# Taking the last two chunks of a two-layer network's final feed-forward layer one at a time instead of as a pair

## The chip, the cores and the metric

The kernel runs on one core of one Trainium2 chip. The metric is the time of one execution on the device in microseconds. All data are float32 in memory; only the recurrent products are split into float16 parts.

## What is computed

The input x has 16 sequences of 128 time steps and 128 features, and a condition of 16 x 128. Two residual layers follow each other. The first is a conditioned attention and a feed-forward part. The second begins with a plain recurrence (an RNN) whose output feeds a complex linear scan, added to x, and ends with

```python
def step(H, xs):                       # GRU, 128 time steps
    xz, xr, xh = xs
    Z = sigmoid(xz + H @ Whz.T + bhz)
    R = sigmoid(xr + H @ Whr.T + bhr)
    H_tilda = tanh(xh + R * H @ Whh.T + bhh)
    H_new = Z * H + (1.0 - Z) * H_tilda
    return H_new, H_new @ Whq.T + bhq   # Y
s = Y @ Win + bin_                      # 64 features
h = relu(s[..., None] * W1 + b1)        # 64 x 16
g = einsum('btmh,mh->btm', h, W2) + b2
x = x + g @ Wout + bout
```

The last four lines are the "last layer" of this document. The 16 inner units are laid out as 8 (NK) pairs: the 128 partitions hold 64 features twice, so that eight relus and eight multiply-adds over 128 partitions give g.

## The kernel before, in words

The 128 time steps are cut into 16 chunks (NCH) of 8 time steps (CT); a chunk of one feature row is 128 columns (CH = 8 steps x 16 sequences). The second layer runs as a software pipeline of ticks k. In tick k the RNN works on chunk k, the scan's front on k - 1, its matrices on k - 2, the GRU on chunk k - 3 and the query projection w_q on chunk k - 4. `run_ticks` (L1448) calls `tick` on each engine; it writes out nine ticks, loops over ten in pairs and writes out the rest, up to k = 20. The GRU's last tick is therefore k = 18. A tick has 8 steps j, one per time step of the recurrences. In each step PE does four small matmuls for each of the three gates (L664 to L668), ACT applies the gate functions (L942 to L962), and DVE forms the products and the new state with two scans (L1371 to L1377, L1412, L1414) and its low part (L1416). Every engine runs its queue in the order written, so work of other parts of the network is put by hand into the gaps of a step: PE has one gap before the candidate gate's matmuls and one behind them, ACT has one between the gate functions and one at the end of the step, DVE has one before the scan and one behind hg_lo.

The last layer works on pairs of chunks: pair p is chunks 2p and 2p + 1, and LAST = 7. Its order for one pair is: w_q matmul by chunk (L779), query copy y_g by chunk (L984), two w_in matmuls (`inner_in`, L695), one copy s_ff of 256 columns (L996), eight relus of 256 columns (L1003), eight sums of 256 columns (`inner_sum`, L1324 for the first, L1328 for the rest; the last writes g_s), two w_y matmuls (`inner_out`, L705), two results of 128 columns added into x_all (`result`, L1335). `inner_in` waits on q_x, so that results that are still to be read are not disturbed. The sums of a pair are spread over two ticks by SUM_SLOT. A float32 matmul shows as two records (x2).

Pair 7 has its second chunk from the GRU only at the end of tick 18, so that ticks 19 and 20 hold nothing but the last layer for pairs 6 and 7: w_q of chunk 15, w_in, s_ff, relus and sums of pair 7, and the branches `pair == LAST` that do w_y and the results of pairs 6 and 7. SyncE stores a pair of chunks (128 KB) whenever its two results are there, in a loop over eight pairs whose addresses come from the loop's register (L276); it waits for all stores at the end. Its stores of v to memory in the first layer (L264, 64 KB) have fixed addresses.

Of the kernel before, what the change touches and what calls it, by code (L numbers as in the profile page):

```python
# [11 lines left out]
ALU = mybir.AluOpType  # L12
# [36 lines left out]
def build(nc, d, out):  # L49

    with ExitStack() as ctx:
        def sb(name, shape, dt=F32):
            return ctx.enter_context(nc.sbuf_tensor(name, shape, dt))

        def sem(name):
# [130 lines left out]
        g_t = sb("g_t", [128, 2 * CH])  # L186
        g_s = sb("g_s", [128, 2 * CH])


# [27 lines left out]
            "y_pe", "y_cp", "i_mm", "i_cp", "q_re", "q_mm", "q_x", "o_mm", "g_acc", "stored"))  # L217

        def v_blocks(queue, par, landed):

            for e in range(8):
                queue.dma_start(v_c[16 * e:16 * e + 16, par, :, :],  # L222
                                v_dram[par][:, 16 * e:16 * e + 16].rearrange("(o k) x -> k o x", o=CT)).then_inc(landed, 16)

        block = ctx.enter_context(nc.Block())

        @block.sync
        def _(sp):
# [44 lines left out]

            with sp.Fori(0, NCH // 2) as p:
                sp.wait_ge(q_x, 2 * p + 2)
                sp.dma_start(out[:, bass.ds(p * 2 * CH, 2 * CH)],  # L276
                             x_all[:, bass.ds(p * 2 * CH, 2 * CH)]).then_inc(stored, 16)
            sp.wait_ge(stored, 16 * (NCH // 2))

        LAST = NCH // 2 - 1  # L280
        W_LOADS, U_LOADS, ATT_LOADS, FF_LOADS, V_LOADS, L1_LOADS = 16 * 1, 16 * 2, 16 * 5, 16 * 3, 16 * 2, 16 * 18
# [140 lines left out]
        def _(pe):  # L422
# [277 lines left out]
            def inner_out(pair, half):  # L700

                at = slice(CH * half, CH * half + CH)
                if half == 0:
                    pe.wait_ge(g_acc, NK * pair + NK)
                mm = pe.matmul(bank[7][:, at], w_y[:, :], g_s[:, at], start=True, stop=True)  # L705
                if half == 1:
                    mm.then_inc(q_mm, 1)

            def tick(k, par, rnn, front, scan, gru, y_, ffn, pair):
                c1, c2, c3, c4 = k - 1, k - 2, k - 3, k - 4  # L710
                odd = 1 - par
                for j in range(CT):
# [24 lines left out]
                    if ffn and par == 1 and j == 2:  # L737
# [5 lines left out]
                        inner_in(pair, 0)  # L743
                    if ffn and par == 0 and j == 2 and not (isinstance(pair, int) and pair in (0, LAST)):
                        pe.wait_ge(i_cp, pair + 1)
                        inner_out(pair - 1, 0)
                    if ffn and par == 1 and j == 3:
                        pe.wait_ge(y_cp, c4 + 1)
                        inner_in(pair, 1)
                    if ffn and par == 0 and j == 3 and not (isinstance(pair, int) and pair in (0, LAST)):  # L750
                        inner_out(pair - 1, 1)
                    if scan and j == 4:

                        for w in range(3):
                            bias(gate(w, par), w)
# [39 lines left out]
                    if scan and j == 6:  # L795
                        gate_x(1, par, c2)
                    if ffn and j == 7 and isinstance(pair, int) and pair == LAST:

                        done = LAST - par
                        pe.wait_ge(i_cp, LAST + 1)  # L800
                        pe.wait_ge(q_x, 2 * done)
                        for half in range(2):
                            inner_out(done, half)
                    if j == 7 and rnn is True and not (isinstance(k, int) and k == NCH - 1):
# [6 lines left out]
            rnn_in(0, 0)  # L811
            run_ticks(pe, tick)


        @block.scalar
        def _(act):
# [110 lines left out]
            def square_step(c1, i):  # L927

                act.wait_ge(a_y, (RSQRT_STEPS + 1) * c1 + i + 1)
                act.activation(rsq_t[:, :, :], rsq[:, :, :], ACT.Square).then_inc(a_yy, 1)  # L930

            def tick(k, par, rnn, front, scan, gru, y_, ffn, pair):
                c1, c2, c3, c4 = k - 1, k - 2, k - 3, k - 4
                odd = 1 - par
                for j in range(CT):
# [19 lines left out]
                    if front and j == 5:  # L955

                        act.wait_ge(a_xc, c1 + 1)
                        act.activation(xc[:, odd, 0, 1:CT + 1, :], xc[:, odd, 2, 1:CT + 1, :], ACT.Copy,
                                       scale=-1.0).then_inc(a_xn, 1)
                    if gru:  # L960
                        act.wait_ge(g_cmm, n + 1)
                        act.activation(add[:, :, 0], gate(2, odd)[:, cols], ACT.Tanh).then_inc(g_hs, 1)  # L962
# [31 lines left out]
                    if ffn and par == 1 and j == 3:  # L994
# [3 lines left out]
                        act.wait_ge(i_cp, pair + 1)  # L998
                    if ffn and j in RELU_AT[par]:
                        kk = RELU_AT[par][j]  # L1000
                        if not (isinstance(pair, int) and pair == 0):
                            act.wait_ge(g_acc, NK * pair - NK + kk + 1)
                        act.activation(relu[:, kk, :], s_ff[:, :], ACT.Relu, bias=b1[:, kk:kk + 1],  # L1003
                                       scale=w1[:, kk:kk + 1]).then_inc(q_re, 1)

            run_ticks(act, tick)


        @block.vector
        def _(dve):  # L1010
# [320 lines left out]
            def result(pair, half):  # L1331

                dve.wait_ge(q_mm, pair + 1)
                at = bass.ds(pair * 2 * CH + half * CH, CH)
                dve.scalar_tensor_tensor(x_all[:, at], bank[7][:, CH * half:CH * half + CH], b_y[:, 0:1],  # L1335
                                         x_all[:, at], ALU.add, ALU.add).then_inc(q_x, 1)

            def rnn_rest(k, par, j):

                dve.wait_ge(r_h16, CT * k + j + 1)  # L1340
                dve.tensor_tensor(r_lo[:, :], h_rnn[:, par, j, :], r_hi[:, :], ALU.subtract).then_inc(r_low, 1)  # L1341
# [20 lines left out]
            def tick(k, par, rnn, front, scan, gru, y_, ffn, pair):  # L1362
                c1, c2, c3, c4 = k - 1, k - 2, k - 3, k - 4
                odd = 1 - par
                for j in range(CT):
# [23 lines left out]
                    if front and j == 4:  # L1389
                        scan_root(c1)  # L1390
                    if ffn and (j, 0) in SUM_SLOT:
                        ffn_sums(par, pair, SUM_SLOT[j, 0])
                    if gru and rnn:
                        dve.wait_ge(g_zhs, n + 1)
# [29 lines left out]
                    if front and j == 5:  # L1424
                        a_inverse(c1, 1)
                    if ffn and (j, 1) in SUM_SLOT:
                        ffn_sums(par, pair, SUM_SLOT[j, 1])
                    if ffn and j == 7 and isinstance(pair, int) and pair == LAST:

                        if par == 0:  # L1430
                            inner_sum(LAST, NK - 1)
                        result(LAST - par, 0)
                        result(LAST - par, 1)

            run_ticks(dve, tick)


# [10 lines left out]
def run_ticks(eng, tick):  # L1448

    def one(k):
        tick(k, k % 2, k < NCH, 1 <= k <= NCH, 2 <= k <= NCH + 1, 3 <= k <= NCH + 2, 4 <= k <= NCH + 3,
             5 <= k <= NCH + 4, (k - 5) // 2)

    for k in range(9):
        one(k)
    with eng.Fori(2, NCH // 2 - 3) as i:
        tick(2 * i + 5, 1, True, True, True, True, True, True, i)
        tick(2 * i + 6, 0, True, True, True, True, True, True, i)  # L1460
    for k in range(NCH - 1, NCH + 5):
        one(k)
# [61 lines left out]
```

## Time and profile before

| what | us |
|---|---|
| median of three runs | 465.76 |
| lowest and highest | 463.39, 469.06 |
| the profiled execution's own time | 469.38 |
| its span, first to last instruction | 467.6 |

The profile is of one execution. PE is TensorE's matmul queue, PEld its weight loads, DVE is VectorE, ACT ScalarE, POOL GpSimd, SP SyncE; a q behind a name is the engine's sequencer. Times are microseconds from the span's start. "L705" is a line of the kernel. The granted clock is given as a share of TensorE's full speed.

### The profile page before, as it was taken

How to read it: one execution, taken by the hardware profiler on the slowest of the kernel's cores; microseconds unless marked ns; L12 is line 12 of the kernel's file. 1: busy time of each engine (PE TensorE's matmuls, PEld its weight loads, DVE VectorE, ACT ScalarE, POOL GpSimd, SP SyncE). 2: the span in 40 equal slices, each digit the busy share in tenths (PEclk: the TensorE clock that was granted, in tenths of full speed). 3: DMA queues.
4: the chain of work that ended last, by engine and by line, in shares of the span. 5: the costliest groups of instructions: out<-in, count | busy, mean ns of one | idle time of the engine just before them, and what ended most of it. 6: DMA issues, size and time to landing. Idle time of an engine off the chain costs nothing.

```text
span 467.6 us, 13150 instructions
## 1 busy us (share of the span) xinstructions
PE 396.0 (85%) x4294; PEld 311.1 (67%) x4294; DVE 325.0 (70%) x1548; ACT 242.7 (52%) x1200; POOL 194.2 (42%) x498
## 2 busy tenths in 40 slices
PE   4769987989689997999899899999999999888652
PEld 3557766766344456787788788788788788676432
DVE  4476888585222457677787888888888888785664
ACT  2433433433315565556666666666666666543343
POOL 3335667577400344523633623623633632633000
PEclk9578999899989997555555555555555555555555
DMA  7411111011100000000000000000000000000000
GB/s 208 98 15 20 19 24 22 14 25 25 17 0 1 0 2 2 1 1 2 2 1 3 1 2 15 2 3 11 0 0 11 0 0 13 4 1 11 2 0 34
DMA packets 26997, 7.16 MB, mean 15 GB/s; under 512 B 21208, under 2 KB 26272, under 8 KB 26944
## 3 DMA queue, kind: packets, MB, share of 16 engines
q1 hardware_dynamic: 25072, 6.16, 5.9%
q8 instruction: 28, 0.46, 0.4%
q10 hardware_dynamic: 1872, 0.34, 0.4%
q14 instruction: 25, 0.20, 0.1%
HBM read 4.38 MB, written 2.10 MB: 14 GB/s over the span
## 4 chain that ended last, share of the span: by engine, by line
PE 50%; DVE 26%; issue 8%; ACT 7%; DMA 5%; SPq 3%; ACTq 1%; POOL 0%; DVEq 0%
PE psum L687 9%; PE psum L667 6%; PE psum L658 4%; PE psum L677 4%; PE psum L601 3%; SPq L222 3%; DMA v_dram<-kv 3%; DVE rh_hi L1371 2%; ACT g_r L942 2%; DVE hg_lo L1416 2%; DVE hg_hi L1412 2%; PE psum L695 2%; DVE rh_lo L1375 2%; PE psum L668 2%; PE psum L705 2%
## 5 line engine op out<-in xcount | busy, mean ns | idle before, releaser
L381 POOL TENSOR_TENSOR fac_a<-root,inv_a 128x64 f32<-128x64 f32 x16 | 5.1, 321 | 139.2 <-DVE inv_a L1316 139.2
L664 PE MATMUL psum<-hg_hi,w_lo 128*128 128x16 f16 x254 | 47.4, 191 | 7.8 <-DVE hg_hi L1412 7.1
L942 ACT ACTIVATE g_r<-psum 128x16 f32<-128x16 f32 x128 | 23.6, 185 | 57.8 <-PE psum L668 57.1
L321 POOL TENSOR_TENSOR kbd<-kv,kmask 128x1024 f32<-128x1024 f32 x16 | 32.8, 2049 | 43.8 <-issue 15.1
L962 ACT ACTIVATE add<-psum 128x16 f32<-128x16 f32 x128 | 23.7, 185 | 44.6 <-PE psum L668 41.8
L664 PEld LDWEIGHTS psum<-hg_hi,w_lo 128*128 128x128 f16 x254 | 33.0, 130 | 20.4 <-DVE hg_hi L1412 18.8
L667 PE MATMUL psum<-hg_lo,w_lo 128*128 128x16 f16 x254 | 38.2, 184 | 7.8 <-DVE hg_lo L1416 2.5
L1371 DVE TENSOR_TENSOR rh_hi<-g_r,hg 128x16 f16<-128x16 f32 x127 | 22.8, 180 | 30.0 <-ACT g_r L942 27.9
L665 PE MATMUL psum<-hg_hi,w_hi 128*128 128x16 f16 x254 | 43.1, 174 | 0.0
L951 ACT ACTIVATE h_rnn<-psum,b_rnn 128x16 f32<-128x16 f32 x128 | 35.7, 279 | 12.0 <-PE psum L668 11.9
L1412 DVE TENSOR_TENSOR_SCAN hg_hi<-keep,add 128x32 f16<-128x32 f32 x128 | 29.1, 227 | 17.5 <-ACT add L962 13.7
L367 POOL TENSOR_TENSOR m<-a,s_w 128x32 f32<-128x32 f32 x128 | 34.6, 270 | 10.0
L658 PE MATMUL psum<-x_all,w_gx 128*128 128x128 f32 (+1 forms) x96 | 36.3, 480 | 1.5 <-DVE x_all L1388 0.6
L1003 ACT ACTIVATE relu<-s_ff,b,w 128x256 f32<-128x256 f32 x64 | 37.2, 591 | 0.0
L1341 DVE TENSOR_TENSOR r_lo<-h_rnn,r_hi 128x16 f16<-128x16 f32 x128 | 23.1, 181 | 19.8 <-ACT r_hi L952 19.1
L952 ACT ACTIVATE r_hi<-psum,b_rnn 128x16 f16<-128x16 f32 x128 | 36.7, 286 | 0.0
L334 POOL TENSOR_TENSOR vbd<-v_c,vmask 128x1024 f32<-128x1024 f32 x16 | 31.5, 1972 | 11.9 <-issue 4.5
L370 POOL TENSOR_TENSOR s_hist<-m 128x16 f32<-128x16 f32 x128 | 32.0, 250 | 10.0
L667 PEld LDWEIGHTS psum<-hg_lo,w_lo 128*128 128x128 f16 x254 | 26.4, 104 | 14.6 <-DVE hg_lo L1416 13.0
L668 PE MATMUL psum<-hg_lo,w_hi 128*128 128x16 f16 x254 | 35.7, 174 | 0.0
L664 PE MATMUL psum<-rh_hi,w_lo 128*128 128x16 f16 x128 | 26.7, 208 | 10.2 <-DVE rh_hi L1371 10.2
L687 PE MATMUL psum<-s_hist,g_out 128*128 128x64 f32 x128 | 34.1, 420 | 0.0
(215 smaller groups left out, 1387.6 us busy)
## 6 DMA issues: line engine op xcount, KB each, us to landing
v_c<-v_dram SPq DMA_DIRECT2D x120, 8.0 KB, 1.8
out_t<-x_all SPq DMA_DIRECT2D x8, 128.0 KB, 1.9
v_dram<-kv SPq DMA_DIRECT2D x15, 64.0 KB, 1.6
x_all<-in_x SPq DMA_DIRECT2D x3, 256.0 KB, 4.9
w_ff<-in_w_ff SPq DMA_DIRECT2D x1, 512.0 KB, 7.3
w_rec<-in_w_rec SPq DMA_DIRECT2D x1, 256.0 KB, 6.4
w_qkv<-in_w_qkv SPq DMA_DIRECT2D x1, 192.0 KB, 2.7
x_all<-in_x SPq DMA_DIRECT2D x1, 192.0 KB, 4.2
```

The lines of the kernel that those rows point to most:

```text
L367: pool.tensor_tensor(m3[:, at, :, 0:2], a4[:, at, :].rearrange("p b (c k) -> p b c k", c=2), bc(s_w[:, :, :], 2, 2), ALU.mult).then_inc(s_ ...
L658: pe.matmul(gate(w, par), w_gx[:, w, :], x_all[:, bass.ds(c * CH, CH)], start=False, stop=False, skip_group_check=True)
L664: pe.matmul(ps, w_lo[:, w, :], hi, start=False, stop=False, skip_group_check=True)
L665: pe.matmul(ps, w_hi[:, w, :], hi, start=False, stop=False, skip_group_check=True)
L667: pe.matmul(ps, w_lo[:, w, :], lo, start=False, stop=False, skip_group_check=True)
L668: pe.matmul(ps, w_hi[:, w, :], lo, start=False, stop=True, skip_group_check=True).then_inc(done, 1)
L687: mm = pe.matmul(ps, g_out[:, h, w, :], state, start=(w == 2 and h == 0), stop=(w == 1), skip_group_check=True)
L942: act.activation(g_r[:, :], gate(0, odd)[:, cols], ACT.Sigmoid).then_inc(g_rs, 1)
L951: act.activation(h_rnn[:, par, j, :], ps, ACT.Tanh, bias=b_rnn[:, 0:1]).then_inc(r_h, 1)
L952: act.activation(r_hi[:, :], ps, ACT.Tanh, bias=b_rnn[:, 0:1]).then_inc(r_h16, 1)
L1003: act.activation(relu[:, kk, :], s_ff[:, :], ACT.Relu, bias=b1[:, kk:kk + 1], scale=w1[:, kk:kk + 1]).then_inc(q_re, 1)
L1412: dve.tensor_tensor_scan(hg_hi[:, :, :].rearrange("p b s -> p (b s)"), keep_, add_, 0.0, ALU.mult, ALU.add).then_inc(g_h16, 1)
```

## The change

Ticks 19 and 20 are gone. Chunks 14 and 15 are called pieces 0 and 1 and get functions, buffers and semaphores of their own, of half the size (128 columns). Piece 0 goes through the last layer inside tick 18, in the gaps of its steps: w_q in step 0, w_in in step 1, the relus in steps 3 to 6, the sums in steps 3 to 7, w_y at the end of step 7. The relus and sums of pair 6 are all in steps 0 to 5 of this tick, and its w_y in step 6; the results of pair 5 move to steps 4 and 5. Behind the ticks stand the results of pair 6 and of piece 0, and piece 1's chain. The new matmuls use banks 4 and 5 of PSUM, which the scan and the RNN have left by then. SyncE's loop is one pair shorter, and the two pieces are stored one by one with fixed addresses (64 KB each). The tiles s_end, gt_end and gs_end are 128 x 2 x 128, relu_end 128 x 2 x 8 x 128. The diff, its added and removed lines alone, without the declarations of these tiles, of the eight semaphores e_*, and of LAST and `last_tick` (true for the written-out k = 18); its parts follow the file, SyncE, PE, ACT, DVE, `run_ticks`:

```diff
...
-            with sp.Fori(0, NCH // 2) as p:
+            with sp.Fori(0, LAST) as p:
...
-            sp.wait_ge(stored, 16 * (NCH // 2))
-        LAST = NCH // 2 - 1
+            for piece in range(2):
+                at = slice(CH * (NCH - 2 + piece), CH * (NCH - 1 + piece))
+                sp.wait_ge(e_x, piece + 1)
+                sp.dma_start(out[:, at], x_all[:, at]).then_inc(stored, 16)
+            sp.wait_ge(stored, 16 * (LAST + 2))
...
+            def end_query(piece):
+                pe.wait_ge(g_h, CT * (NCH - 2 + piece) + CT)
+                if piece == 0:
+                    pe.wait_ge(u_cp, NCH)
+                else:
+                    pe.wait_ge(r_h16, T)
+                pe.matmul(bank[4 + piece][:, 0:CH], w_q[:, :], hg[:, piece, :, :, 1],
+                          start=True, stop=True).then_inc(e_w, 1)
+            def end_in(piece):
+                pe.wait_ge(e_y, piece + 1)
+                pe.matmul(bank[4 + piece][:, CH:2 * CH], w_in[:, :], y_g[:, CH * piece:CH * piece + CH],
+                          start=True, stop=True).then_inc(e_i, 1)
+            def end_out(piece):
+                pe.wait_ge(e_acc, NK * piece + NK)
+                pe.matmul(bank[4 + piece][:, 2 * CH:3 * CH], w_y[:, :], gs_end[:, piece, :],
+                          start=True, stop=True).then_inc(e_mm, 1)
...
-                    if ffn and par == 0 and j == 2 and not (isinstance(pair, int) and pair in (0, LAST)):
+                    if ffn and par == 0 and j == 2 and not (isinstance(pair, int) and pair == 0):
...
-                    if ffn and par == 0 and j == 3 and not (isinstance(pair, int) and pair in (0, LAST)):
+                    if ffn and par == 0 and j == 3 and not (isinstance(pair, int) and pair == 0):
...
+                    if last_tick(k) and j == 0:
+                        end_query(0)
+                    if last_tick(k) and j == 6:
+                        pe.wait_ge(q_x, 2 * LAST - 2)
+                        inner_out(LAST - 1, 0)
...
-                    if ffn and j == 7 and isinstance(pair, int) and pair == LAST:
-                        done = LAST - par
-                        pe.wait_ge(i_cp, LAST + 1)
-                        pe.wait_ge(q_x, 2 * done)
-                        for half in range(2):
-                            inner_out(done, half)
+                    if last_tick(k) and j == 1:
+                        end_in(0)
+                    if last_tick(k) and j == 6:
+                        inner_out(LAST - 1, 1)
+                    if last_tick(k) and j == 7:
+                        end_out(0)
...
+            end_query(1)
+            end_in(1)
+            end_out(1)
...
+            def end_query(piece):
+                act.wait_ge(e_w, piece + 1)
+                act.activation(y_g[:, CH * piece:CH * piece + CH], bank[4 + piece][:, 0:CH],
+                               ACT.Identity, bias=b_q[:, 0:1]).then_inc(e_y, 1)
+            def end_in(piece):
+                act.wait_ge(e_i, piece + 1)
+                act.activation(s_end[:, piece, :], bank[4 + piece][:, CH:2 * CH], ACT.Identity,
+                               bias=b_in[:, 0:1]).then_inc(e_s, 1)
+                act.wait_ge(e_s, piece + 1)
+            def end_relu(piece, kk):
+                act.activation(relu_end[:, piece, kk, :], s_end[:, piece, :], ACT.Relu, bias=b1[:, kk:kk + 1],
+                               scale=w1[:, kk:kk + 1]).then_inc(e_re, 1)
...
+                    if last_tick(k) and j == 1:
+                        end_query(0)
+                    if last_tick(k) and j == 2:
+                        end_in(0)
+                    if last_tick(k) and j in (3, 4, 5, 6):
+                        end_relu(0, (0, 1, 2, 5)[j - 3])
...
-                    if ffn and j in RELU_AT[par]:
-                        kk = RELU_AT[par][j]
+                    relu_at = {0: 3, 1: 4, 2: 5, 3: 6, 4: 7} if last_tick(k) else RELU_AT[par]
+                    if ffn and j in relu_at:
+                        kk = relu_at[j]
...
+                    if last_tick(k) and j in (5, 6):
+                        for kk in {5: (3, 4), 6: (6, 7)}[j]:
+                            end_relu(0, kk)
...
+            end_query(1)
+            end_in(1)
+            for kk in range(NK):
+                end_relu(1, kk)
...
+            def end_sum(piece, kk):
+                dve.wait_ge(e_re, NK * piece + kk + 1)
+                if kk == 0:
+                    dve.tensor_scalar(gt_end[:, piece, :], relu_end[:, piece, kk, :], w2[:, kk:kk + 1], b2[:, 0:1],
+                                      ALU.mult, ALU.add).then_inc(e_acc, 1)
+                else:
+                    dve.wait_ge(e_acc, NK * piece + kk)
+                    g_new = gs_end if kk == NK - 1 else gt_end
+                    dve.scalar_tensor_tensor(g_new[:, piece, :], relu_end[:, piece, kk, :], w2[:, kk:kk + 1],
+                                             gt_end[:, piece, :], ALU.mult, ALU.add).then_inc(e_acc, 1)
+            def end_result(piece):
+                dve.wait_ge(e_mm, piece + 1)
+                at = slice(CH * (NCH - 2 + piece), CH * (NCH - 1 + piece))
+                dve.scalar_tensor_tensor(x_all[:, at], bank[4 + piece][:, 2 * CH:3 * CH], b_y[:, 0:1],
+                                         x_all[:, at], ALU.add, ALU.add).then_inc(e_x, 1)
...
-                    if ffn and (j, 0) in SUM_SLOT:
+                    if ffn and (j, 0) in SUM_SLOT and not last_tick(k):
...
+                    if last_tick(k) and j < 6:
+                        inner_sum(pair, j + 2)
+                    if last_tick(k) and j in (6, 7):
+                        for kk in {6: (3, 4), 7: (6, 7)}[j]:
+                            end_sum(0, kk)
...
-                    if ffn and (j, 1) in SUM_SLOT:
+                    if ffn and (j, 1) in SUM_SLOT and not last_tick(k):
...
-                    if ffn and j == 7 and isinstance(pair, int) and pair == LAST:
-                        if par == 0:
-                            inner_sum(LAST, NK - 1)
-                        result(LAST - par, 0)
-                        result(LAST - par, 1)
+                    if last_tick(k) and j in (4, 5):
+                        result(LAST - 2, j - 4)
+                    if last_tick(k) and j in (3, 4, 5, 6):
+                        end_sum(0, (0, 1, 2, 5)[j - 3])
...
+            result(LAST - 1, 0)
+            result(LAST - 1, 1)
+            end_result(0)
+            for kk in range(NK):
+                end_sum(1, kk)
+            end_result(1)
...
-        tick(k, k % 2, k < NCH, 1 <= k <= NCH, 2 <= k <= NCH + 1, 3 <= k <= NCH + 2, 4 <= k <= NCH + 3,
-             5 <= k <= NCH + 4, (k - 5) // 2)
+        tick(k, k % 2, k < NCH, 1 <= k <= NCH, 2 <= k <= NCH + 1, 3 <= k <= NCH + 2, 4 <= k <= NCH + 1,
+             5 <= k <= NCH + 2, (k - 5) // 2)
...
-    for k in range(NCH - 1, NCH + 5):
+    for k in range(NCH - 1, NCH + 3):
```

## Rows read from the trace of the kernel before

**Rows 1.** The page: its first line, span and number of instructions.
```profile
span 467.6 us, 13150 instructions
```

**Rows 2.** Windows: stretch, length, busy time (count) by engine, PE clock, DMA share, GB/s.
```profile
0.00:187.00 187.00, 154.15 (x1738) 108.46 (x1739) 108.96 (x321) 76.56 (x289) 86.06 (x106) 0.92 0.15 31
...
440.00:468.00 28.00, 12.36 (x99) 8.74 (x96) 14.58 (x68) 11.54 (x44) 0.00 (x0) 0.50 0.04 14
```

**Rows 3.** The chain of waits from 454 us on: start us, us, what.
```profile
454.57 0.80 PE psum L779 x2
...
455.74 1.21 PE psum L695 x4
...
456.98 0.48 ACT s_ff L996
...
458.12 0.42 DVE g_t L1324
...
459.30 0.34 DVE x_all L1335
...
462.49 0.50 DVE g_s L1328
...
463.12 1.21 PE psum L705 x4
```

**Rows 4.** Timeline of the tail: start us, us, engine, line, operation, tiles, [idle before].
```profile
454.32 0.20 DVE L1414 TENSOR_TENSOR_SCAN hg<-keep,add 128x32 f32<-128x32 f32 x1
...
455.04 0.60 DVE L1335 SCALAR_TENSOR_TENSOR x_all<-psum,b_y,x_all 128x128 f32<-128x128 f32 x2
455.41 0.37 ACT L984 ACTIVATE y_g<-psum,b_q 128x128 f32<-128x128 f32 x1 [0.84 <-PE psum L779]
...
457.48 4.04 ACT L1003 ACTIVATE relu<-s_ff,b,w 128x256 f32<-128x256 f32 x8
...
459.56 2.83 DVE L1328 SCALAR_TENSOR_TENSOR g_t<-relu,w,g_t 128x256 f32<-128x256 f32 x5
...
464.35 0.61 DVE L1335 SCALAR_TENSOR_TENSOR x_all<-psum,b_y,x_all 128x128 f32<-128x128 f32 x2 [1.38 <-PE psum L705]
```

**Rows 5.** Timeline of the last GRU tick: two scans and what lies between.
```profile
443.43 0.23 DVE L1412 TENSOR_TENSOR_SCAN hg_hi<-keep,add 128x32 f16<-128x32 f32 x1 [0.51 <-ACT add L962]
...
444.22 0.77 PE L705 MATMUL psum<-g_s,w_y 128*128 128x128 f32 x2
...
451.43 0.48 DVE L1328 SCALAR_TENSOR_TENSOR g_t<-relu,w,g_t 128x256 f32<-128x256 f32 x1
...
452.03 0.23 DVE L1412 TENSOR_TENSOR_SCAN hg_hi<-keep,add 128x32 f16<-128x32 f32 x1
```

**Rows 6.** Timeline of VectorE: the operation that stands once in every full tick.
```profile
396.36 0.28 DVE L1388 TENSOR_TENSOR x_all<-psum,x_all 128x128 f32<-128x128 f32 x1
...
414.23 0.28 DVE L1388 TENSOR_TENSOR x_all<-psum,x_all 128x128 f32<-128x128 f32 x1
```

**Rows 7.** Timeline of VectorE: two dependent operations of 128 columns.
```profile
388.95 0.28 DVE L1285 SCALAR_TENSOR_TENSOR rsq_u<-rsq_t,mag 128x128 f32<-128x128 f32 x1
389.27 0.29 DVE L1291 SCALAR_TENSOR_TENSOR rsq<-rsq_u,rsq 128x128 f32<-128x128 f32 x1
```

**Rows 8.** Timeline of SyncE's stores and a copy; then the page's issues (us to landing).
```profile
70.66 0.27 ACT L860 ACTIVATE kv<-psum 128x128 f32<-128x128 f32 x1
...
70.95 0.34 SPq L264 DMA_DIRECT2D v_dram<-kv  x1
...
465.24 0.34 SPq L276 DMA_DIRECT2D out_t<-x_all  x1
...
out_t<-x_all SPq DMA_DIRECT2D x8, 128.0 KB, 1.9
v_dram<-kv SPq DMA_DIRECT2D x15, 64.0 KB, 1.6
```

More of the change, by code:

```diff
@@ L187, in build @@
         g_s = sb("g_s", [128, 2 * CH])
+        s_end = sb("s_end", [128, 2, CH])
+        relu_end = sb("relu_end", [128, 2, NK, CH])
+        gt_end = sb("gt_end", [128, 2, CH])
+        gs_end = sb("gs_end", [128, 2, CH])
         ld_c, ld_w, ld_u, ld_att, ld_ff, ld_v, ld_rec, ld_l1, ld_b = (
@@ L217, in build @@
             "y_pe", "y_cp", "i_mm", "i_cp", "q_re", "q_mm", "q_x", "o_mm", "g_acc", "stored"))
+        (e_w, e_y, e_i, e_s, e_re, e_acc, e_mm, e_x) = (
+            sem(n) for n in ("e_w", "e_y", "e_i", "e_s", "e_re", "e_acc", "e_mm", "e_x"))
         def v_blocks(queue, par, landed):
@@ L225, in build, with last_tick @@
         block = ctx.enter_context(nc.Block())
+        LAST = NCH // 2 - 1
+        def last_tick(k):
+            return isinstance(k, int) and k == NCH + 2
         @block.sync
```

## The prediction

> **What bounds the kernel now.** I read the page first: the span is 467.6 us, and the execution that it comes from took 469.38, so 1.78 us lie outside the span [rows 1]. The windows by stage come next: TensorE has a granted clock of 0.92 over the first 187 us and 0.50, the 1.2 GHz level, in the last 28, where it is busy for less than half of the time [rows 2]. So the end of the run is no stage of an engine at its limit; it is a chain of hand-overs. The chain of waits from 454 us on shows it: the GRU's last state is written, and from then on every piece stands alone on the path: w_q, the query copy, w_in, s_ff, eight relus of which only the first counts, eight sums, w_y, the results, the store [rows 3]. The timeline gives the ends: the last state is written at 454.32 + 0.20 = 454.52, the last result at 464.35 + 0.61 = 464.96, the span ends at 467.6 [rows 4]. That is a tail of 13.08 us behind the recurrence, 10.44 of it computing over two chunks at a time. The change works on this tail alone. Ticks 0 to 17 keep their instructions.
>
> **What moves into the last GRU tick.** The tick is k = 18, eight steps from 437.4 to 454.5. Its pitch is fixed by the round PE, ACT, DVE: the scans that write hg_hi start at 443.43 and 452.03, four steps later, 2.15 each; all nine starts from 436.97 to 454.18 have that pitch within 0.01. A w_y matmul lies in one of these steps (444.22, 0.77) and a 256-column sum in another (451.43, 0.48), and neither moves a scan [rows 5]. So one such instruction per gap is free.
> The changed tick holds six sums of pair 6 in steps 0 to 5 (one a step, before the scan: free by that row); three more half matmuls for chunk 14 and the two w_y of pair 6 (one a gap on PE: free); on ACT two copies and one relu a step at most between the gate activations, and up to two relus at a step's end, 0.39 + 0.49 = 0.88 against some 0.97 idle. The end sums of chunk 14 stand alone behind the scan in steps 3 to 6, with a result of 0.34 in front in steps 4 and 5: near the limit, taken as 0. Each of these waits on an engine and has the next gate operation of its own engine queued behind it: PE's w_in of step 1 waits for ACT's query copy of the same step (due 0.3 us earlier), ACT's relus for the copy of s a step before, DVE's sums for relus that ACT ended in the gap before. A wait that comes true late stretches the recurrence by as much.
> What doesn't fit is the pair of dependent sums before the scan, in steps 6 and 7. A 128-column sum I take at 0.34, what the result of the same form and size lasts (459.30 in rows 3), and its pitch in a chain at 0.34 + 0.11, the gap that the 256-column sums leave ((2.83 - 0.48)/4 = 0.59 pitch, 0.11 of it idle) [rows 3, 4]. The scan starts 0.60 behind the first sum today [rows 5]; with the second sum at 0.45 and the scan 0.26 later (instructions that don't depend on each other overlap by 0.08) it is 0.71. Two steps: **+0.22**. Ends: 0, and 0.67, if the tick grows to the longest full tick, 414.23 - 396.36 = 17.87 against 17.20; that one also carries the other recurrence [rows 6].
> **What is late next.** PE's last instruction of the tick is chunk 14's w_y; it waits for that chunk's eighth sum, and chunk 15's w_q is queued behind it. The sum ends at some 454.5 and w_y starts 0.14 later at 454.63, while the last state is there at 454.74. Two matmuls in a row take 1.21 (463.12), so chunk 15's w_q ends at 455.84 rather than 455.60 [rows 3]: **+0.24**, ends 0 and 0.80 (a whole matmul ahead of it).
> Behind the tick DVE does three results (some 0.86) and is through by 456; its first sum of chunk 15 is due at 458. ACT and PE are idle by then. The stores of pair 6 and of chunk 14 are issued near 456 on SP's queue, and the last one not before 462: covered.
>
> **The tail for one chunk**, term by term, before and after:
> - w_q's end to the start of s: 456.98 - 455.37 = 1.61 [rows 3]. PE is not held by the query copy alone: inner_in waits on q_x for the two results that end at 455.04 + 0.60 = 455.64 [rows 4]. After: copy 0.37, one w_in 0.80 (w_q's row), three hand-overs of 0.04, together 1.29. **-0.32**; if one w_in took the 1.21 of two, +0.09.
> - s to the first sum: 458.12 - 456.98 = 1.14. The copy of 128 columns takes 0.37 and that of 256 0.48, so a half is 0.10 cheaper [rows 3, 4]: 0.37 + 0.03 + 0.54 = 0.94. **-0.20**.
> - First sum to the end of g_s: 462.99 - 458.12 = 4.87; in it two results of pair 6 (459.30) sit between sums and cost 0.33 [rows 3]. After: the second sum waits for its relu, 0.39 behind the first (ACT's pitch is (4.04 - 0.59)/7 = 0.49, less 0.10 for half the columns [rows 4]), then 6 x 0.45 and 0.34: 3.43. **-1.44**. Bounds of the sum's pitch: 0.39, where ACT's relus bind (two dependent 128-column operations of DVE stand only 0.32 apart [rows 7]), and 0.59, the 256-column pitch. I take 0.45, being the same form with a pointer operand and two waits. Ends: -1.86 and -0.46.
> - g_s to the result: 464.35 - 462.99 = 1.36; with one matmul 0.14 + 0.80 + 0.03 = 0.97. **-0.39**, worst 0.
> - The result: 0.61 for two, 0.34 for one. **-0.27**.
> - Result's end to the span's end: 467.6 - 464.96 = 2.64, namely 0.28 to the issue at 465.24, 1.9 to landing, 0.46 of closing. The last store leaves the loop, and its address is fixed. A store of that kind, v_dram, is issued at 70.95, 0.02 behind the copy's end at 70.93, and its 64 KB land in 1.6 [rows 8]: 0.02 + 1.6 + 0.46 = 2.08. **-0.56**; ends 0 and -0.66.
> Here a rule of the Trainium skill can be weighed: DMA: Bandwidth & Descriptors, section "Anatomy of one DMA", puts about 2.0 us of fixed cost on a transfer and bytes over 436e9 on top, most of it the receipt of the write. By it, half the bytes would save 0.15 where the rows give 0.3, and the sum would be 0.15 us smaller. The rows decide.
>
> **Sum.** 0.22 + 0.24 - 0.32 - 0.20 - 1.44 - 0.39 - 0.27 - 0.56 = -2.72 us. The profiled execution would come to 469.38 - 2.72 = 466.66; it lies 3.6 above the median of the runs, so from 465.76 the forecast is 463.0, 0.6% faster. A measurement of this kernel tells about 1% from no change, so this counts as the same.
>
> **Rivals.**
> 1. Half-size instructions hardly get cheaper: the time is a fixed cost an instruction. For it: 128 columns take 0.34 where 256 take 0.48, 71%. Against it: that is still less, and 0.32 is seen as a pitch. If sums, relus and copies kept their 256-column cost, the sums' term would shrink to the -0.33 of the results and that of s to 0; 0.46 - 0.32 - 0.33 - 0.39 - 0.27 and a store that is issued earlier by 0.26 but lands no sooner make -1.11: 464.65.
> The Trainium skill speaks for this one: VectorE: DVE Perf Modes, section on the TRN2 errata, has SBUF-source operations pay a fixed latency each and wants tiles of 512 elements or more. The trace agrees in kind (0.48 against 0.34).
> 2. The cover fails (slower). Piece 0's operations stand in the queues of PE, ACT and DVE in front of GRU instructions, and each waits on another engine. If one comes late, it holds the recurrence, and in the worst case chunk 14's whole chain is laid end to end in the tick: 0.80 + 0.37 + 0.80 + 0.37 + 0.54 + 3.43 + 0.97 + 0.34 and eight hand-overs of 0.04 are 7.94 us; against a tail gain of 3.18 that is +4.8: 470.5. It decides from 3.2 us of stretch, 0.4 a step. Against it: each producer is placed a gap or more ahead of its consumer, and gaps of 0.5 to 0.6 are there [rows 5]. The full ticks bear more work with 0.67 of stretch [rows 6].
> 3. The time outside the tail moves as well: the three runs of one program spread from 463.39 to 469.06. With the clock at 0.92 for 187 us and 0.50 later [rows 2], a change of level 6 us later, say, would give some 2 us or more to a stage whose matmuls then run at twice the rate. The change doesn't touch this, but it can carry the median to 460.5 or less.
>
> **Chances and range.** Forecast 0.72 (its own gain 1.7 to 3.7 us); rival 1, 0.12; rival 2, 0.04; rival 3 (over 1% faster), 0.12. All bounds together bad would leave nothing of the gain, all good -3.8; that they fall together is unlikely, so the mechanism gives 462.0 to 464.7. The spread of the runs, -2.4 and +3.3 about their median, is larger than this and about half of it stays in a median: 460.6 to 466.0. Over 1% faster (under 461.1): 0.12. Over 1% slower: 0.02, half of rival 2. Within 1%: 0.86.
>
> **What the changed profile would show.** Scans in the last tick at 2.15, the last two steps at 2.26; last state to span end about 10.2 + 0.1 instead of 13.08; w_q of chunk 15 started just behind a w_y; eight sums at a pitch of 0.45; no results between them; the last store issued within 0.1 of the result and landing in 1.6. Wrong would be: a pitch of 0.55 or more (rival 1), steps over 2.5 with ACT or PE idle in front of a semaphore of the end pieces (rival 2), or a last tick that starts at another time than 437.4 by more than 1 us (rival 3).

## The result, and the profile after

Over 22 runs each the changed kernel has a median of 463.62 us and the kernel before 466.14, a difference of 2.5; the ratio of the runs compared is 0.9925 (95% interval 0.9905 to 0.9944). That ratio flatters the change: only runs within 1.5% of a kernel's fastest count in it, and one run at 457.6 us thereby shut out seven slower runs of the changed kernel. The two medians give 0.9946, and a second comparison, t1_after below, gives 0.9952 (0.9928 to 0.9976). The profiled execution has a span of 461.8 us against 467.6.

The chain of waits of the changed kernel, from the end of the last tick on (start us, us, what), answers to [rows 3]:

```profile
451.06 0.36 DVE gs_end L1422
...
451.46 0.80 PE psum L742 x2
452.26 0.44 PE psum L730 x2
...
452.73 0.38 ACT y_g L978
...
453.15 0.81 PE psum L736 x2
...
453.98 0.38 ACT s_end L984
...
454.38 0.49 ACT relu_end L990
454.87 0.39 ACTq L51
455.26 1.93 ACT relu_end L990 x5
457.19 0.35 DVE gt_end L1422
...
457.63 0.36 DVE gt_end L1422
...
458.09 0.36 DVE gs_end L1422
...
458.50 0.81 PE psum L742 x2
...
459.33 0.35 DVE x_all L1429
```

And its timeline at the same place, which answers to [rows 4]:

```profile
451.46 0.20 DVE L1513 TENSOR_TENSOR_SCAN hg<-keep,add 128x32 f32<-128x32 f32 x1
...
451.79 0.60 DVE L1410 SCALAR_TENSOR_TENSOR x_all<-psum,b_y,x_all 128x128 f32<-128x128 f32 x2
...
453.98 0.37 ACT L984 ACTIVATE s_end<-psum,b_in 128x128 f32<-128x128 f32 x1 [0.89 <-PE psum L736]
454.38 3.18 ACT L990 ACTIVATE relu_end<-s_end,b,w 128x128 f32<-128x128 f32 x8
454.91 0.35 DVE L1417 TENSOR_SCALAR gt_end<-relu_end,w,b 128x128 f32<-128x128 f32 x1 [2.26 <-ACT relu_end L990]
455.36 2.62 DVE L1422 SCALAR_TENSOR_TENSOR gt_end<-relu_end,w,gt_end 128x128 f32<-128x128 f32 x6
458.09 0.35 DVE L1422 SCALAR_TENSOR_TENSOR gs_end<-relu_end,w,gt_end 128x128 f32<-128x128 f32 x1
...
459.33 0.35 DVE L1429 SCALAR_TENSOR_TENSOR x_all<-psum,b_y,x_all 128x128 f32<-128x128 f32 x1 [0.89 <-PE psum L742]
```

The last state is there at 451.46 + 0.20 = 451.66, the last result at 459.68, the span ends at 461.8. The tail is 10.14 us; it was 13.08. In the place of eight sums of 256 columns with two results between them stand eight of 128 with nothing between; pair 6's results are computed from 451.79 to 452.39, where VectorE would be idle. Between 454.87 and 457.19 the chain names ACT's relus, but it is the sums that bind there: eight relus in 3.18 us come some 0.39 apart, the sums 0.455 ((458.09 - 455.36)/6), so that the relus run ahead. Before piece 1's w_q (452.26 in the chain) stands piece 0's w_y (451.46), held until piece 0's last sum (451.06) ended.

The timeline of SyncE in the changed kernel's last microseconds, and what the view of DMA issues says of that store (64 KB, us to landing); [rows 8] hold those of before:

```profile
459.71 0.36 SPq L292 DMA_DIRECT2D out_t<-x_all  x1
```

```profile
out_t<-x_all SPq DMA_DIRECT2D x1, 64.0 KB, 1.7
```

The last GRU tick, from the scan before it to the scan of its last step, has grown from 17.21 to 17.54 us. VectorE's timeline shows a pair of dependent sums in front of a scan:

```profile
448.26 0.17 DVE L1471 TENSOR_TENSOR add<-g_z,hg 128x16 f32<-128x16 f32 x1
448.34 0.80 DVE L1422 SCALAR_TENSOR_TENSOR gt_end<-relu_end,w,gt_end 128x128 f32<-128x128 f32 x2
449.06 0.22 DVE L1511 TENSOR_TENSOR_SCAN hg_hi<-keep,add 128x32 f16<-128x32 f32 x1
```

Scan follows scan by 2.27 us in steps 6 and 7 and by 2.15 to 2.21 in the others.

### The profile page after: what moved, and what is told of

Same layout as the page of the kernel before. It is cut to its first block, busy times and chain, and to the rows that moved or that the text cites. A ratio compares the mean times of both kernels' runs of the same rounds, so it can differ in the third digit from the quotient of the medians.

```text
span 461.8 us, 13169 instructions
## 1 busy us (share of the span) xinstructions
PE 393.8 (85%) x4294; PEld 310.8 (67%) x4294; DVE 325.1 (70%) x1556; ACT 244.3 (53%) x1209; POOL 194.7 (42%) x498
## 4 chain that ended last, share of the span: by engine, by line
PE 49%; DVE 26%; issue 8%; ACT 8%; DMA 5%; SPq 3%; ACTq 1%; POOL 0%; DVEq 0%
PE psum L701 9%; PE psum L681 6%; PE psum L672 4%; PE psum L691 4%; PE psum L615 3%; SPq L229 3%; DMA v_dram<-kv 3%; DVE rh_hi L1465 3%; ACT g_r L1003 2%; DVE hg_hi L1511 2%; DVE rh_lo L1469 2%; DVE hg_lo L1515 2%; PE psum L682 2%; PE psum L709 2%; PE psum L719 2%
## 5 line engine op out<-in xcount | busy, mean ns | idle before, releaser
L1071 ACT ACTIVATE relu<-s_ff,b,w 128x256 f32<-128x256 f32 x56 | 33.1, 592 | 0.0
```

## The experiments

All tails are from the last state's end (hg) to the span's end, all ticks from the scan before step 0 to the scan of step 7; both are read from the timeline of each kernel's own profile. Spans are printed to 0.1 us, so a tail in this table may be off by 0.05 and a difference of two tails by 0.1; where a smaller difference matters, it is given from the trace's own nanoseconds. In these, the three kernels that were profiled twice (the changed one, e5_no_pairs and e7_sums_on_pe) agree with themselves within 0.01 us in the last tick and within 0.012 in the tail, while the times of whole runs scatter by 3 us and more. So one profile of each variant settles a question about the tail, and only the whole gain was timed over many runs.

| kernel | last tick | tail | sum against before |
|---|---|---|---|
| before | 17.21 | 13.08 | |
| changed | 17.54 | 10.14 | -2.61 |
| b1_store_alone | 17.22 | 12.80 | -0.27 |
| e6_pair_at_end | 17.23 | 12.24 | -0.82 |
| e3_no_cover | 17.23 | 13.50 | +0.44 |
| e1_one_store | 17.51 | 10.45 | -2.33 |
| e2_loop_store | 17.52 | 10.28 | -2.49 |
| e4_wy_late | 17.52 | 10.01 | -2.76 |
| e5_no_pairs | 17.30 | 9.99 | -3.00 |
| e7_sums_on_pe | 17.29 | 8.65 | -4.35 |

**The pair again.** e6_pair_at_end takes chunks 14 and 15 as a pair from the copy of s on. Chunk 14's w_q and w_in stay in the tick, as in the changed kernel:

```diff
-            end_in(1)
-            end_out(1)
+            pe.wait_ge(q_x, 2 * LAST)
+            pe.wait_ge(e_y, 2)
+            inner_in(LAST, 1)
+            inner_out(LAST, 0)
+            inner_out(LAST, 1)
```

and on ACT and DVE the old 256-column copy, relus, sums and results instead of the end_* ones.

> The changed kernel with its last two chunks again as a pair behind the tick (256 columns from the copy of s on, two w_y, two results, one store of 128 KB with a fixed address), while all of pair 6 stays in the last tick. From the durations of the kernel before the tail comes to 12.2 us: so moving pair 6 and the fixed address would be worth 0.9 of the 2.94, and taking the chunks one at a time 2.07. The last tick should be near 17.25, as the pairs of sums are gone. The rival, that most of the gain came from clearing pair 6 out of the tail, gives 10.5 to 11.

Measured: tail 12.24, tick 17.23. VectorE's tail in its timeline:

```profile
455.80 0.41 DVE L1399 TENSOR_SCALAR g_t<-relu,w,b 128x256 f32<-128x256 f32 x1 [2.61 <-ACT relu L1080]
456.31 3.43 DVE L1403 SCALAR_TENSOR_TENSOR g_t<-relu,w,g_t 128x256 f32<-128x256 f32 x6
459.88 0.48 DVE L1403 SCALAR_TENSOR_TENSOR g_s<-relu,w,g_t 128x256 f32<-128x256 f32 x1
...
461.68 0.61 DVE L1410 SCALAR_TENSOR_TENSOR x_all<-psum,b_y,x_all 128x128 f32<-128x128 f32 x2 [1.31 <-PE psum L718]
```

Clearing pair 6 out of the tail, chunk 14's w_in in the tick and the fixed address are together worth 0.84 us: 0.26 up to the copy of s, 0.31 in the sums, the rest at w_y and the store. Taking the two chunks one at a time is worth 12.24 - 10.14 = 2.10, of which 0.28 is the half-size store (e1_one_store below), less the 0.31 by which the tick grows. The rival is out.

**The cover.** e3_no_cover keeps the half-size pieces and takes piece 0 out of the tick:

```diff
-                    for kk in {6: (3, 4), 7: (6, 7)}[j]:
-                        end_sum(0, kk)
...
+            for kk in range(NK):
+                end_sum(0, kk)
             for kk in range(NK):
                 end_sum(1, kk)
```

(the same on PE and ACT; piece 0's result after piece 1's fourth sum).

> The changed kernel with piece 0 behind the tick, one at a time still: its w_q, w_in, relus and sums stand in front of those of piece 1. Without the tick's cover DVE has sixteen sums of 0.455 in a row from 3.0 us behind the last state; with w_y, the results and the store the tail is 13.9 us, more than the 13.08 before, at a tick of 17.25. If piece 0's chain could hide beside piece 1's own waits, the tail would stay under 11.

Measured: tail 13.50. Sixteen sums stand in a row, piece 0's first at 453.93 and piece 1's last ending at 460.97:

```profile
453.93 0.35 DVE L1408 TENSOR_SCALAR gt_end<-relu_end,w,b 128x128 f32<-128x128 f32 x1 [2.40 <-ACT relu_end L987]
454.38 2.62 DVE L1413 SCALAR_TENSOR_TENSOR gt_end<-relu_end,w,gt_end 128x128 f32<-128x128 f32 x6
457.11 0.35 DVE L1413 SCALAR_TENSOR_TENSOR gs_end<-relu_end,w,gt_end 128x128 f32<-128x128 f32 x1
457.38 0.34 DVE L1408 TENSOR_SCALAR gt_end<-relu_end,w,b 128x128 f32<-128x128 f32 x1
...
459.00 0.34 DVE L1420 SCALAR_TENSOR_TENSOR x_all<-psum,b_y,x_all 128x128 f32<-128x128 f32 x1
459.26 1.25 DVE L1413 SCALAR_TENSOR_TENSOR gt_end<-relu_end,w,gt_end 128x128 f32<-128x128 f32 x3
...
460.62 0.35 DVE L1413 SCALAR_TENSOR_TENSOR gs_end<-relu_end,w,gt_end 128x128 f32<-128x128 f32 x1
```

The expectation was 0.4 too long, since it let nothing overlap between the pieces: piece 1's first sum starts 0.27 behind piece 0's last (457.38 against 457.11) and not 0.455, and piece 0's result at 459.00 delays the next sum by some 0.07 and not by 0.3. Half-size pieces by themselves lose 0.44 us against the kernel before (0.50 in the trace's nanoseconds, where the span is not rounded); the tick's cover, 3.36 us in the tail for 0.31 in the tick, is what makes the change a gain.

**The store.** One store of both chunks, then two stores whose addresses come from a loop, then the kernel before with fixed-address half stores alone:

```diff
-            for piece in range(2):
-                at = slice(CH * (NCH - 2 + piece), CH * (NCH - 1 + piece))
-                sp.wait_ge(e_x, piece + 1)
-                sp.dma_start(out[:, at], x_all[:, at]).then_inc(stored, 16)
+            at = slice(CH * (NCH - 2), CH * NCH)
+            sp.wait_ge(e_x, 2)
+            sp.dma_start(out[:, at], x_all[:, at]).then_inc(stored, 16)
```

> The changed kernel with its last two chunks stored by one store of 128 KB with a fixed address, once both are there. By the forecast's split of the store term the issue stays 0.02 behind the result and only the landing grows from 1.6 to 1.9: last state to span end 10.44 us instead of 10.14. By the rule on a fixed cost and bytes over 436e9 it would grow by 0.15, to 10.29. If the whole gain were the fixed address, nothing would change: 10.14.

Measured: last result's end to the span's end 2.43 instead of 2.12, tail 10.45. In the trace's nanoseconds the stretch is 2.39 instead of 2.11, and all of the 0.28 lies in the landing, 1.95 against 1.67. The store is issued at 460.70, 0.03 behind the result, and the view of DMA issues has 1.9 for its landing:

```profile
460.70 0.36 SPq L291 DMA_DIRECT2D out_t<-x_all  x1
```

```profile
out_t<-x_all SPq DMA_DIRECT2D x1, 128.0 KB, 1.9
```

```diff
+            with sp.Fori(0, 2) as p:
+                sp.wait_ge(e_x, p + 1)
+                sp.dma_start(out[:, bass.ds(p * CH + CH * (NCH - 2), CH)],
+                             x_all[:, bass.ds(p * CH + CH * (NCH - 2), CH)]).then_inc(stored, 16)
```

> The changed kernel with its two last stores in a loop, their addresses from the loop's register, 64 KB each. The forecast puts 0.26 on this (0.28 from result to issue in the kernel before, 0.02 for a fixed address): last state to span end 10.40 instead of 10.14, landing unchanged. The rival, that only the size of the store counts, gives 10.14.

Measured: 2.26 instead of 2.12; the issue at 460.63 stands 0.19 behind the result's end at 460.44, against 0.28 in the kernel before. So an address from the loop's register costs 0.16 to 0.25 at the issue, the other 64 KB 0.28 at the landing, and the two together make the term (0.25 each against the kernel before). What fills the time at the issue stands in the trace: SyncE's sequencer has a register operation and a move ahead of the store, at 460.47 and 460.57 here and at 464.98 and 465.16 in the kernel before; a store with a fixed address has neither. Why they stand further apart in the kernel before is open.

```diff
-            with sp.Fori(0, NCH // 2) as p:
+            with sp.Fori(0, NCH // 2 - 1) as p:
...
+                sp.wait_ge(q_x, NCH - 1 + piece)
+                sp.dma_start(out[:, at], x_all[:, at]).then_inc(stored, 16)
```

> The kernel before with one part of the change alone: the stores of the last two chunks with fixed addresses, 64 KB each. The forecast's term is 0.5 to 0.6: last state to span end 12.5 us instead of 13.08, and the last tick at 17.21 as before. If the store's gain needs the rest of the change, 13.1. It also gives a second profile of code that is the kernel before up to its last microseconds: its first scan of the last tick would lie anywhere from 433 to 437 if that time is scatter between runs, and at 437 if the ticks before it differ between the two kernels.

Measured: tail 12.80, a gain of 0.28 where 0.5 to 0.6 was expected. The timeline of SyncE has the two stores merged; a window that starts behind the first shows the second by itself, at 460.93, though its result was there at 460.75:

```profile
460.52 0.84 SPq L281 DMA_DIRECT2D out_t<-x_all  x2
```

```profile
460.93 0.43 SPq L281 DMA_DIRECT2D out_t<-x_all  x1
```

The first half's store, 0.36 long, kept SyncE busy when the second's data came: results 0.26 apart, issues 0.41 apart. Of the 0.25 at the issue only 0.10 was gained, and at the landing 0.18. In the changed kernel the two pieces are some 7 us apart, and this doesn't arise. The profile also answers the question on the ticks before: the scan in front of its last tick starts at 432.74, in code that is the kernel before's up to there, whose own profile has 436.97. The eleven profiles with the change or a variant of it have 432.64 to 435.93. The 3.2 us by which the changed kernel's profile was ahead on reaching that tick are scatter between runs. They are there long before: the GRU's very first scan starts at 174.73 in that profile and at 178.18 in the profile before, 3.45 apart.

**What was late next.** e4_wy_late moves piece 0's w_y, e5_no_pairs also breaks up the pairs of sums:

```diff
-                    if last_tick(k) and j == 7:
-                        end_out(0)
...
             end_query(1)
             end_in(1)
+            end_out(0)
             end_out(1)
```

> The changed kernel with piece 0's w_y behind piece 1's w_in in PE's queue, so that piece 1's w_q finds PE free. The last tick stays 17.54 from scan to scan. Forecast's term for the collision: w_q of piece 1 ends 0.84 behind the last state instead of 1.04, so last state to span end 9.94. The rival, that w_q started as soon as the state was there anyway, gives 10.14.

Measured: tick 17.52, tail 10.01. In the timeline w_q starts 0.06 behind the last state (450.49), and w_y goes through behind w_in:

```profile
450.55 0.80 PE L730 MATMUL psum<-hg,w_q 128*128 128x128 f32 x2 [0.83 <-DVE hg L1512]
451.80 0.80 PE L736 MATMUL psum<-y_g,w_in 128*128 128x128 f32 x2 [0.46 <-ACT y_g L977]
452.39 0.64 PE L742 MATMUL psum<-gs_end,w_y 128*128 128x128 f32 x2
```

From the last state to ACT's first end relu it is 2.55 us instead of 2.72: 0.17 are gained there, and by the trace's nanoseconds all of it remains at the end of the tail (9.96 against 10.13; the 0.13 of the table is the rounding of the spans).

```diff
-                        for kk in {6: (3, 4), 7: (6, 7)}[j]:
-                            end_sum(0, kk)
+                        end_sum(0, {6: 3, 7: 5}[j])
...
-                        end_sum(0, (0, 1, 2, 5)[j - 3])
+                        end_sum(0, (0, 1, 2, 4)[j - 3])
...
             result(LAST - 1, 1)
+            end_sum(0, 6)
+            end_sum(0, 7)
             end_result(0)
```

> As e4_wy_late, and no two dependent sums of piece 0 before a scan: one in steps 6 and 7 each, one more behind the scan in step 6, and the last two behind the tick, where DVE is idle for 2.3 us. If the pairs cause the stretch of steps 6 and 7 (2.27 each instead of 2.15), the last tick falls from 17.54 to 17.30 and the tail stays at 9.94. If the stretch comes from PE or ACT work in these steps, the tick stays near 17.5. If the two sums delay piece 1's chain, the tail grows by up to 0.9.

Measured: tick 17.30, tail 9.99. VectorE's timeline has the scans of steps 6 and 7 2.15 apart, and the two late sums behind them:

```profile
449.82 0.23 DVE L1509 TENSOR_TENSOR_SCAN hg_hi<-keep,add 128x32 f16<-128x32 f32 x1 [0.26 <-ACT add L1028]
...
451.97 0.23 DVE L1509 TENSOR_TENSOR_SCAN hg_hi<-keep,add 128x32 f16<-128x32 f32 x1 [0.25 <-ACT add L1028]
...
452.96 0.34 DVE L1421 SCALAR_TENSOR_TENSOR gt_end<-relu_end,w,gt_end 128x128 f32<-128x128 f32 x1
453.41 0.35 DVE L1421 SCALAR_TENSOR_TENSOR gs_end<-relu_end,w,gt_end 128x128 f32<-128x128 f32 x1
454.88 0.35 DVE L1428 SCALAR_TENSOR_TENSOR x_all<-psum,b_y,x_all 128x128 f32<-128x128 f32 x1 [1.12 <-PE psum L742]
455.38 0.35 DVE L1416 TENSOR_SCALAR gt_end<-relu_end,w,b 128x128 f32<-128x128 f32 x1
```

Both are as expected: the pairs were the stretch of those steps, 0.22 us against e4_wy_late, and the late sums are through at 453.76, 1.6 us before piece 1's first one (piece 0's result ends only 0.15 before it). What is left is step 2 at 2.22. There, in the chain of waits, ACT's tanh starts 0.06 late behind a separate wait of ACT's sequencer; it is gone in e3_no_cover and e6_pair_at_end, which have no copy of s and no wait on it in that step. It was not tried by itself.

**Past both kernels.** The eight dependent sums are the tail's longest piece, 3.53 of 10.14 us. e7_sums_on_pe is e5_no_pairs with them cut up:

```diff
+            pool.tensor_tensor(wy_k[:, :, :], bc(w_y[:, :], 1, NK - ND), bc(w2[:, ND:NK], 2, 128),
+                               ALU.mult).then_inc(e_pre, 1)
...
+                pe.matmul(bank[5][:, 2 * CH:3 * CH], wy_k[:, i, :], relu_end[:, 1, ND + i, :],
+                          start=(i == 0), stop=False)
...
+                dve.tensor_scalar(v_end[:, kk, :], s_end[:, 1, :], w1[:, kk:kk + 1], nb1[:, kk:kk + 1],
+                                  ALU.mult, ALU.max).then_inc(e_v, 1)
```

(ND = 3; nb1 is -b1; the constant b2 + sum of w2 * b1 over these three goes in with the first sum.)

> As e5_no_pairs, and in piece 1 the eight dependent sums are cut up: ACT makes five relus that PE takes straight with weights scaled by w2 (GpSimd makes them behind its last tick), adding up in PSUM; DVE makes the other three as max(s*w1, -b1), whose constant goes into the bias, and sums them. PE then ends six matmuls about 3.4 us behind the copy of s, where the eight sums and w_y took 4.94: last state to span end 8.4 us instead of 9.99. If matmuls with changing weights don't overlap (0.80 each), PE needs 4.8 from the first relu and the tail stays near 9.9.

Measured: tail 8.65. From the timeline of its tail:

```profile
453.19 0.37 ACT L1007 ACTIVATE s_end<-psum,b_in 128x128 f32<-128x128 f32 x1 [0.89 <-PE psum L753]
453.59 2.04 ACT L1013 ACTIVATE relu_end<-s_end,b,w 128x128 f32<-128x128 f32 x5
453.67 0.86 DVE L1562 TENSOR_SCALAR v_end<-s_end,w,nb 128x128 f32<-128x128 f32 x3 [1.17 <-ACT s_end L1007]
...
454.23 2.48 PE L874 MATMUL psum<-relu_end,wy_k 128*128 128x128 f32 x10 [0.65 <-ACT relu_end L1013]
...
455.60 0.35 DVE L1572 SCALAR_TENSOR_TENSOR gs_end<-v_end,w,gt_end 128x128 f32<-128x128 f32 x1
...
456.50 0.63 PE L877 MATMUL psum<-gs_end,w_y 128*128 128x128 f32 x2
457.17 0.35 DVE L1452 SCALAR_TENSOR_TENSOR x_all<-psum,b_y,x_all 128x128 f32<-128x128 f32 x1 [1.22 <-PE psum L877]
```

Five relus, three cheap operations and three sums run side by side, and PE works from 454.23 to 457.13: from the copy's end to w_y's end 3.57 us, where it took 4.94. The five matmuls take 2.48 = 0.80 + 4 x 0.42, so changing weights does not keep them apart; PE is now what binds, and the 0.15 between the first relu's end (454.08) and its first matmul, which is 0.10 more than the 0.05 to 0.06 elsewhere, is more than half of the 0.17 that the expectation of 3.4 us for this stretch lacked.

**Timed.** The changed kernel (12 runs), e5_no_pairs (8) and e7_sums_on_pe (6) on one chip against the kernel before (19 runs, median 466.30):

> The changed kernel again, timed beside the others on one chip. By the profiles' last tick and tail it should be 2.6 us (13.08 + 17.21 - 10.14 - 17.54) under the kernel before, ratio 0.9944. If the ticks before also got faster, as the 5.8 us between the two first profiles suggests, the ratio would be near 0.988.

Measured: 464.07 us median, ratio 0.9952 (0.9928 to 0.9976); the estimate from its last tick and tail, 0.9944, is inside. The interval is a gain of 1.1 to 3.4 us, so it is the tails and not the times that tell the terms apart.

> e5_no_pairs timed: 0.39 us less than the changed kernel by its profile (tick 17.30, tail 9.99), so 3.0 us under the kernel before, ratio 0.9936. That is too little beside t1_after to be told from it by time alone.

Measured: 463.61, ratio 0.9936 (0.9912 to 0.9960), the expected figure; as said, not to be told from the changed kernel by time alone.

> e7_sums_on_pe timed: tick 17.29 and tail 8.65 make 4.35 us less than the kernel before, ratio 0.9907, and 1.74 less than the changed kernel. If GpSimd's extra multiplications or the longer program cost something ahead of the last tick, the ratio is nearer to 0.994.

Measured: 461.93, ratio 0.9905 (0.9876 to 0.9935), expected 0.9907. GpSimd's added operations run from 421.35 to 423.89 in the profile of e7_sums_on_pe, well ahead of the last tick at 433.42. Its runs have 2.0 to 2.1 us outside the span, and once 3.0, where those of the other kernels have 1.8; the runs do not show why. It is the fastest of the kernels here, 0.5% under the changed one by the medians, though the two intervals overlap a little.

## Why the prediction was right

The forecast was 463.0 us and a gain of 2.72; measured were 463.62 and 2.5, with 2.61 in the profiles' last tick and tail. Of the 0.6 us between forecast and time, 0.38 is the starting point: the forecast subtracted from a median of three runs, 465.76, and over 22 runs the kernel before has 466.14. Step by step, from the lines above against [rows 3] and [rows 4]:

| step | forecast | measured | from |
|---|---|---|---|
| last tick | +0.22 | +0.33 | 17.54 - 17.21 |
| last state to query copy's start | +0.24 | +0.18 | 1.07 - 0.89 |
| copy's start to s | -0.32 | -0.32 | 1.25 - 1.57 |
| s to first sum | -0.20 | -0.21 | 0.93 - 1.14 |
| sums | -1.44 | -1.34 | 3.53 - 4.87 |
| g_s to result | -0.39 | -0.47 | 0.89 - 1.36 |
| result | -0.27 | -0.26 | 0.35 - 0.61 |
| store and end | -0.56 | -0.52 | 2.12 - 2.64 |
| together | -2.72 | -2.61 | |

Each term was off by 0.11 at most. Without their signs the errors add up to 0.41, and the total is off by 0.11, so a part of its closeness is luck: errors up and down cancelled.

- **Last tick.** The mechanism was the one named: two dependent sums before a scan, 0.11 to 0.12 a step; e5_no_pairs takes 0.22 of it away. The rest was taken as nothing and is not: 0.06 in step 2 and some 0.03 over the other steps.
- **w_q behind w_y.** Right in place and nearly in size; e4_wy_late shows it by removing it. Piece 0's last sum starts at 451.06 and w_y at 451.46, 0.04 behind the sum's end rather than the 0.14 that was assumed.
- **The sums.** The forecast's pitch of 0.45 is the measured one, (458.09 - 455.36)/6 = 0.455. The term missed 0.10, most of it at its start: the second sum came 0.45 behind the first and not 0.39. Its relu and the first sum both ended at 455.26, and it started 0.10 later, as every sum does behind its predecessor, where the forecast allowed the 0.03 of a single hand-over. Of the 0.455, 0.35 are the sum and 0.10 lie between it and the next, with a separate wait of VectorE's sequencer in them (the chain has DVEq L1420 there). The two operations of [rows 7], 0.32 apart, have 0.04 between them. Each sum waits for two semaphores and the operations of [rows 7] for one, so the second wait is probably a part of the pitch; no run took it away.
- **g_s to the result.** The 0.14 before w_y was carried over from the pair; measured is 0.06 (458.44 to 458.50). e6_pair_at_end, with the same two matmuls as before, has 0.06 too, so it is not their number. The traces show where the 0.14 comes from: in the kernel before a separate semaphore instruction of PE's sequencer (L704, 463.01 to 463.06) stands ahead of this w_y, and the changed kernel and e6_pair_at_end have none there. The same kind of instruction, and again 0.14 to 0.15, stands ahead of w_in in e6_pair_at_end and ahead of the first relu's matmul in e7_sums_on_pe. It comes where a matmul waits for more than one semaphore, of which the kernel before has several at that place. It was not taken away by itself.
- **The store.** The split was right in kind. Landing of 64 KB took 1.7, not 1.6, and 0.03 passed before the issue. The Trainium skill's rule (DMA: Bandwidth & Descriptors, "Anatomy of one DMA": a fixed cost near 2 us and bytes over 436e9), which that page gives for DMAs issued by GpSimd, would, as an estimate, have the other 64 KB cost 0.15. These stores are issued by SyncE, and e1_one_store has 0.28 more from result to end, nearly twice as much.

**Rival 1**, that halves cost as much as wholes, is refuted by the pitch of 0.455 against 0.59, and by e6_pair_at_end: 2.10 us lie in taking one chunk at a time. The fixed part that it speaks of is real (0.455 is 77% of 0.59, for half the columns), and e3_no_cover shows its price as soon as both pieces are on the path. **Rival 2**, the failing cover, did not come: no step exceeded 2.27 us. With the cover taken away by hand, e3_no_cover, the two pieces cost 3.05 us more than the changed kernel and 0.44 more than the kernel before. That is far from the 7.94 of the rival's worst case. The second chain adds hardly more than its eight sums (sixteen from 453.93 to 460.97 are 7.04 us, eight were 3.53); the rest of it runs beside them on PE and ACT. **Rival 3**, a shift of the time outside the tail, appears in single profiles (the changed kernel's was 3.2 us ahead at the last tick), but not in medians, and b1_store_alone is as early with the old ticks. The run of 457.6 may be a case of it; it has no profile.

## What to carry to other kernels

Where a run ends in a chain of hand-overs, split the last work item until only its final part depends on the last result, and put the rest into gaps of the stage before; the split alone loses (e3_no_cover), the cover is what pays. Look in each engine's queue for what now stands in front of the last part: here a matmul and two pairs of dependent operations cost 0.4 of 3.0 us. Read such a gain from the durations in the profile's tail, which repeat within 0.02 us here, and not from two spans, which differ by 3 us for other reasons.

## What the runs showed of the hardware that was not expected

A second store queued right behind a first waits for it at the issue: data 0.26 us apart, issues 0.41 apart (b1_store_alone). The form of an address counts: 0.03 us from result to issue with a fixed one, 0.19 and 0.28 with one from a loop's register. Where a separate semaphore instruction of the sequencer stands ahead of a matmul, it starts 0.14 to 0.15 behind what it waited for instead of 0.04 to 0.06 (the kernel before, e6_pair_at_end, e7_sums_on_pe). And halving doesn't save the same on every form: the first sum (one tensor, two pointers) fell from 0.41 to 0.35 us, the others (two tensors, one pointer) from 0.48 to 0.35.
